# A fused attention and MLP kernel: the order of ScalarE's and VectorE's work at two MLP borders, projection weights loaded by column tiles, and one transpose for all biases

## The diff under test

In the prologue the weights Wq, Wk and Wv come in tiles of 128 columns and all rows, not of 128 rows and all columns, in the order of `T_SEQ`. TensorE transposes a tile into one bank of a ring of four (4 to 7), and makes the part of the first fold that belongs to an inner tile as soon as Wq's and Wk's tile of it are there. It begins with eight transposes of the identity into bank 7. The second fold runs from bank 4, and the transposes of the first x stand ahead of its last tile. The expert biases land in the same tile as the other biases (`bias_rows`), and one transpose makes all 92 columns where there were ten. SyncE issues the first load of x right after the bias loads, and `wk_raw` lies elsewhere for that.

In the MLP the list of ScalarE in round 2 has the GELU "21" ahead of the fifth eviction, the sixth eviction ahead of the conversion of w2, and the eighth at its end, not at the start of round 3; in rounds 10 to 18 conversions of w1 stand elsewhere. The list of VectorE is changed at round 2 (`c` of "12"), at round 17 (`dve_s`), and at round 18 (the third second-layer sum stands two or three operations earlier).

```diff
+        T_SEQ = ((0, 0), (1, 0), (0, 1), (1, 1), (0, 2), (1, 2), (0, 3), (1, 3), (2, 0), (2, 1), (2, 2), (2, 3))
+
+        def load_weight_tile(queue, i, d):
+            dst, landed = raws[i]
+            cols = slice(d * P, (d + 1) * P)
+            queue.dma_start(dst[:, :, cols], square[i][:, :, cols]).then_inc(landed[d], 16)
+
         def pe_prologue(pe):
             pe.wait_ge(ident_ready, 1)
-            for i, (src, landed, bank0) in enumerate(((wq_raw, wq_in, 0), (wk_raw, wk_in, 4), (wv_raw, wv_in, 0))):
-                if i == 2:
-                    pe.wait_ge(wtr_lo, KT)
-                for t in range(KT):
-                    pe.wait_ge(landed[t], 16)
-                    for k in range(KT):
-                        last = nc.tensor.transpose(ps[bank0 + k][:, t * P:(t + 1) * P],
-                                                   src[:, t, k * P:(k + 1) * P], ident[:, :])
-                        if t == KT - 1:
-                            last.then_inc(wtr_mm, 1)
-            for m in range(KT):
+            for _ in range(8):
+                nc.tensor.transpose(ps[7][:, 0:P], ident[:, :], ident[:, :])
+
+            def weight_tile(c):
+                i, d = T_SEQ[c]
+                src, landed = raws[i]
+                pe.wait_ge(landed[d], 16)
+                if c >= 4:
+                    pe.wait_ge(wtr_lo, c - 3)
+                for k in range(KT):
+                    last = nc.tensor.transpose(ps[4 + c % 4][:, k * P:(k + 1) * P], src[:, k, d * P:(d + 1) * P],
+                                               ident[:, :])
+                last.then_inc(wtr_mm, 1)
+
+            def fold_scores(d):
+                pe.wait_ge(wtr_lo, 2 * d + 2)
+                for m in range(KT):
+                    last = mm3(ps[m][:, :], wt_hi[0][:, d, m * P:(m + 1) * P], wt_lo[0][:, d, m * P:(m + 1) * P],
+                               wt_hi[1][:, d, :], wt_lo[1][:, d, :], d == 0, d == KT - 1)
+                    if d == KT - 1:
+                        last.then_inc(fold_mm, 1)
+
+            def fold_values(m):
                 for k in range(KT):
                     if m == 0:
-                        pe.wait_ge(wtr_lo, KT + k + 1)
-                    last = mm3(ps[4 + m][:, :], wt_hi[0][:, k, m * P:(m + 1) * P], wt_lo[0][:, k, m * P:(m + 1) * P],
-                               wt_hi[1][:, k, :], wt_lo[1][:, k, :], k == 0, k == KT - 1)
-                last.then_inc(fold_mm, 1)
-            pe.wait_ge(wtr_lo, 3 * KT)
-            pe.wait_ge(wp_l, 1)
-            for m in range(KT):
-                for k in range(KT):
-                    last = mm3(ps[m][:, :], wt_hi[2][:, k, m * P:(m + 1) * P], wt_lo[2][:, k, m * P:(m + 1) * P],
+                        pe.wait_ge(wtr_lo, 3 * KT)
+                        pe.wait_ge(wp_l, k // 2 + 1)
+                    last = mm3(ps[4 + m][:, :], wt_hi[2][:, k, m * P:(m + 1) * P], wt_lo[2][:, k, m * P:(m + 1) * P],
                                wp_hi[:, k, :], wp_lo[:, k, :], k == 0, k == KT - 1)
                 last.then_inc(fold_mm, 1)
-            pe.wait_ge(fold_lo, 1)
+
+            for c in range(4):
+                weight_tile(c)
+            fold_scores(0)
+            for c in range(4, 8):
+                weight_tile(c)
+            fold_scores(1)
+            for c in range(8, 12):
+                weight_tile(c)
+            fold_scores(2)
+            fold_scores(3)
+            fold_values(0)
+            fold_values(1)
+            pe.wait_ge(fold_lo, KT)
             pe.wait_ge(bias_in, 16 * len(BIAS))
-            nc.tensor.transpose(ps[4][:, 0:NROW], bias_rows[0:NROW, :], ident[0:NROW, 0:NROW])
             pe.wait_ge(bd_in, 16 * B)
-            for b in range(B):
-                last = nc.tensor.transpose(ps[4][:, 64 + MT * b:64 + MT * (b + 1)],
-                                           bd_rows[0:MT, b * P:(b + 1) * P], ident[0:MT, 0:MT])
             pe.wait_ge(bu_in, 16 * B)
-            last = nc.tensor.transpose(ps[4][:, 128:128 + B * KT], bu_rows[0:B * KT, :], ident[0:B * KT, 0:B * KT])
-            last.then_inc(bias_mm, 1)
+            nc.tensor.transpose(ps[3][:, 0:NCOL], bias_rows[0:NCOL, :], ident[0:NCOL, 0:NCOL]).then_inc(bias_mm, 1)
+            fold_values(2)
+            pe_tr(pe, 0)
+            fold_values(KT - 1)
 
         def pe_tr(pe, n, tiles=range(4)):
             pe.wait_ge(x_in, 16 * (n + 1))
             for k in (3, 0, 1, 2) if n == 2 else tiles:
                 if n == 0:
-                    pe.wait_ge(fold_lo, KT + k + 1)
+                    if k == KT - 1:
+                        pe.wait_ge(bias_ready, 3)
...
 
         def pe_y(pe, n):
             b, i = divmod(n, 2)
-            if n == 0:
-                pe.wait_ge(fold_lo, KT)
-                pe.wait_ge(bias_ready, 3)
-            elif n == 2:
...
                     if it == 2:
                         act_evac(act, b, k)
 
-                if it == 3:
-                    act_evac(act, b, 7)
                 new, old = it < QB, 0 <= it - 1 < QB
                 ph, pph = phase_of(it), phase_of(it - 1)
                 flat, border = NQ + 2 <= it < 2 * NQ + 2, it == 2 * NQ + 1
@@ -846,13 +866,13 @@
                 down(0)
                 if border:
                     act_w2(act, b, it - 1)
-                if it == 2:
+                if it in (2, 2 * NQ + 2):
                     act_w1_first(act, b, it + 1, 1)
                 if new and ph != 1 and it != 1:
                     act_gelu(act, b, it, "11")
                 if it == 0:
                     act_gelu(act, b, 1, "11")
-                if 0 < it < QB - 1 and not flat and it != 2:
+                if 0 < it < QB - 1 and not flat and it not in (2, 2 * NQ + 2):
                     act_w1_first(act, b, it + 1, 1)
...
@@ -864,45 +884,58 @@
                 down(3)
                 if it > 1 and new and ph < 2:
                     act_s(act, b, it, 2)
+                if flat and not border:
+                    act_w1_first(act, b, it + 1, 1)
+                if it == 2:
+                    act_gelu(act, b, it - 1, "21")
                 down(4)
-                if flat:
-                    act_w1_first(act, b, it + 1, 1)
+                down(5)
                 if old and pph != 1 and not border:
                     act_w2(act, b, it - 1)
                 if old:
                     if pph == 1:
                         act_c21_copy(act, b, it - 1)
                     else:
-                        act_gelu(act, b, it - 1, "21")
+                        if it != 2:
+                            act_gelu(act, b, it - 1, "21")
                         act_hid(act, b, it - 1, "21")
-                down(5)
+                if border:
+                    act_w1_first(act, b, it + 1, 1)
                 for name in cms_t.get(it, ()):
                     act_t(act, b, 1, name)
                 if new and ph != 1:
                     act_hid(act, b, it, "11")
                 down(6)
+                down(7)
                 if old and pph != 1:
                     act_gelu(act, b, it - 1, "12")
                     act_hid(act, b, it - 1, "12")
 
         def act_prologue(act):
             act.dma_start(exp_i[:, :], row_of(experts)).then_inc(experts_in, 16)
-            act_tiles(act, wtr_mm, 0, 0, lambda k: wt_hi[0][:, k, :], wtr_hi)
-            for (src, n), off in zip(BIAS, offs):
-                act.dma_start(bias_rows[off:off + n // P, :], src.rearrange("(r p) -> r p", p=P)).then_inc(bias_in, 16)
-            act_tiles(act, wtr_mm, KT, 4, lambda k: wt_hi[1][:, k, :], wtr_hi)
-            act_tiles(act, wtr_mm, 2 * KT, 0, lambda k: wt_hi[2][:, k, :], wtr_hi)
+            for c, (i, d) in enumerate(T_SEQ):
+                act.wait_ge(wtr_mm, c + 1)
+                act_copy(wt_hi[i][:, d, :], ps[4 + c % 4][:, :]).then_inc(wtr_hi, 1)
+                if c == 1:
+                    for (src, n), off in zip(BIAS, offs):
+                        act.dma_start(bias_rows[off:off + n // P, :], src.rearrange("(r p) -> r p", p=P)).then_inc(bias_in, 16)
             act.wait_ge(wp_in, 16)
...
@@ -1393,10 +1431,10 @@
                 dve_w1_first(dve, b, it + 1, (0, 1))
                 dve_w1_second(dve, b, it)
                 dve_hid(dve, b, it - 1, "11")
-                dve_s(dve, b, it + 1)
                 dve_c21_pre(dve, b, it - 1)
                 dve_w2(dve, b, it - 1)
                 dve_hid(dve, b, it - 1, "21")
+                dve_s(dve, b, it + 1)
                 dve_s_pre(dve, b, it, 5)
                 dve_s_pre(dve, b, it, 2)
...
@@ -1489,8 +1527,11 @@
                     dve_c(dve, b, it, "11")
                 late = pph == 1 or it == 1
                 if 0 < it < QB - 1 and not late:
-                    dve_w1_first(dve, b, it + 1)
-                if not first_down:
+                    dve_w1_first(dve, b, it + 1, (0, 1) if first_down else (0, 1, 2))
+                if first_down:
+                    down(2)
...
```

(89 more changed lines are left out.)

## What the kernel has to compute

```python
# x: (8, 256, 512) float32, 8 sequences; codes: (8,), stream: (8,) in 0..2
scale = V ** (-0.5)
q = x @ Wq
k = x @ Wk
v = x @ Wv
attn = softmax(einsum('btd,bTd->btT', q, k) * scale, axis=-1)
attn_out = einsum('btT,bTd->btd', attn, v) @ Wp + bp
cms_out = gelu(attn_out @ cW1 + cb1) @ cW2 + cb2 + one_hot(codes, V)[:, None, :]
concat = concatenate([attn_out, cms_out], axis=-1)
modifier = gelu(concat @ mW1 + mb1) @ mW2 + mb2
y = clip(x + cms_out + modifier, 0.0, 1.0)
# an expert of each sequence: Wd, bd, Wu, bu, g, b = tables[stream]
h = y + gelu(y @ Wd + bd) @ Wu + bu
out = (h - mean(h)) * rsqrt(var(h) + 1e-5) * g + b
```

## Baseline

| | |
|---|---|
| median of 3 runs | 1058.91 us (1058.80 to 1058.94) |
| profiled execution | 1058.77 us, span 1057.0 us |
| TensorE busy | 1038.5 us (98%) |
| weight loads of TensorE, overlapped | 867.6 us (82%) |
| VectorE busy | 784.3 us (74%) |
| ScalarE busy | 531.8 us (50%) |
| granted TensorE clock, mean | 0.999 |
| DMA | 101.61 MB, 96 GB/s, 16 engines 27.4% busy with the main queue |

### Its profile

One profiled execution on the slowest core, in us unless ns is written; L12 is line 12 of the kernel. 1 busy time (PEld: TensorE's weight loads), 2 busy tenths in 40 slices (PEclk: granted clock), 3 DMA queues, 4 the chain that ended last, 5 costly groups with the idle time before them and its releaser, 6 DMA issues. The chain is left out here.

```text
span 1057.0 us, 13881 instructions
## 1 busy us (share of the span) xinstructions
PE 1038.5 (98%) x4922; PEld 867.6 (82%) x4922; DVE 784.3 (74%) x1363; ACT 531.8 (50%) x970; POOL 7.5 (1%) x18
## 2 busy tenths in 40 slices
PE   8999999999999999999999999999999999999997
PEld 7889878888888778888889887888888887888886
DVE  4436966776588888787766796677757888887798
ACT  4425874544255443433575387544435544334357
POOL 0000000000000000000000000000000000000001
PEclk9999999999999999999999999999999999999999
DMA  5600121120133233210844222311004322423142
GB/s 192 241 8 20 60 81 40 48 73 21 60 129 130 100 124 116 99 61 12 312 154 120 80 80 80 120 41 68 32 21 159 140 77 103 143 102 116 40 160 80
DMA packets 54718, 101.61 MB, mean 96 GB/s; under 512 B 3102, under 2 KB 31866, under 8 KB 50810
## 3 DMA queue, kind: packets, MB, share of 16 engines
q1 hardware_dynamic: 54560, 100.70, 27.4%
q10 hardware_dynamic: 90, 0.02, 0.0%
HBM read 79.74 MB, written 20.97 MB: 95 GB/s over the span
## 5 line engine op out<-in xcount | busy, mean ns | idle before, releaser
L221 PE MATMUL bank<-hid_hi,w_lo 128*128 128x512 f32 x512 | 200.5, 392 | 6.3 <-DVE acc L1105 2.6
L657 ACT ACTIVATE sbc<-sbc,bias 128x512 f32<-128x512 f32 x112 | 81.0, 725 | 245.7 <-DVE sbc L1080 184.7
L222 PE MATMUL bank<-hid_hi,w_hi 128*128 128x512 f32 x512 | 199.3, 389 | 0.0
L223 PE MATMUL bank<-hid_lo,w_hi 128*128 128x512 f32 x512 | 199.3, 389 | 0.0
L1105 DVE TENSOR_TENSOR acc<-bank,acc 128x512 f32<-128x512 f32 x224 | 153.8, 687 | 55.0 <-PE bank L223 54.8
L221 PE MATMUL bank<-ta_hi,w_lo 128*128 128x512 f32 x448 | 174.8, 390 | 0.0
L223 PE MATMUL bank<-ta_lo,w_hi 128*128 128x512 f32 x448 | 174.4, 389 | 0.0
L222 PE MATMUL bank<-ta_hi,w_hi 128*128 128x512 f32 x448 | 174.3, 389 | 0.0
L1080 DVE TENSOR_TENSOR sbc<-bank,sbc 128x512 f32<-128x512 f32 x144 | 98.1, 686 | 40.0 <-PE bank L223 39.8
L566 ACT ACTIVATE sbc<-bank 128x512 f32<-128x512 f32 x112 | 66.4, 595 | 113.3 <-PE bank L223 113.1
L221 PEld LDWEIGHTS bank<-hid_hi,w_lo 128*128 128x128 f32 x512 | 96.1, 188 | 30.6 <-issue 6.3
(11 more groups left out here) (227 smaller groups left out, 1545.5 us busy)
## 6 DMA issues: line engine op xcount, KB each, us to landing
w_raw<-in_L_cond_mW SPq DMA_DIRECT2D x48, 512.0 KB, 3.4
w_raw<-in_L_cond_cW SPq DMA_DIRECT2D x32, 512.0 KB, 4.4
pre_d<-sbc SPq DMA_DIRECT2D x10, 1024.0 KB, 3.9
sbc<-pre_d SPq DMA_DIRECT2D x10, 1024.0 KB, 7.3
x_raw<-in_x SPq DMA_DIRECT2D x4, 1024.0 KB, 6.2
e_raw<-in_L_cond_W_down SPq DMA_DIRECT2D x8, 512.0 KB, 5.6
e_raw<-in_L_cond_W_up SPq DMA_DIRECT2D x8, 512.0 KB, 4.2
out<-acc SPq DMA_DIRECT2D x16, 256.0 KB, 2.1
```

Of the source, the lines that this page charges most:

```text
L221: nc.tensor.matmul(dst, w_l, a_h, start=start, stop=False, **kw)
L222: nc.tensor.matmul(dst, w_h, a_h, start=False, stop=False, **kw)
L223: return nc.tensor.matmul(dst, w_h, a_l, start=False, stop=stop, **kw)
L657: nc.scalar.activation(dst, dst, ACT.Gelu, **kw).then_inc(g_done[key], 1)
```

## Expected

The prediction took TensorE to bound the kernel nearly everywhere; 5.4 us from the MLP borders plus 2.2 us from the prologue made 7.6 us, giving 1051.3 us, between 1048.5 and 1055.5 us.

## Timing with the edit

The kernel needs nearly the same time, 0.21% less.

The changed kernel takes 1056.72 us (median of 20 runs, 1054.90 to 1057.90) against 1058.76 us before (20 runs, 1058.18 to 1059.39): 2.0 us less, a ratio of 0.9979 (95% interval 0.9972 to 0.9985). It is faster by 0.2%, outside the range that was given. Its runs lie over 3.0 us, those of the kernel before over 1.2 us.

A forecast was written before the change was run, and what follows sets the result against it.

The forecast's parts named there:

- the three waits that TensorE showed at the borders: MLP borders, per batch: 1.3 us for a VectorE sum, 1.1 us ScalarE eviction, 0.6 us hid_lo; 5.4 of 6.1 us back.
- the forecast's notion: MLP borders: the awaited instruction goes ahead of conversions that nothing needs yet; 5.4 us expected back.
- items that come late in their turn: MLP borders: some of what is pushed back may be late, so 5.4 us expected of 6.1 us.
- 2.2 us were forecast: Prologue: y starts at 35.4 us instead of 37.63 us, 2.2 us gained.
- The price of a packet: Prologue weight loads: 34 ns for 512 bytes, extrapolated from 79 ns for 1,730 and 64 ns for 1,310 bytes.
- The feared case: Prologue rival: 512-byte packets cost 64 ns, y starts 8.9 us late, kernel takes 1061.7 us; chance of slower 0.04.
- the last tile: Prologue: twelfth weight tile lands at about 16 us, transposed at 16.8 us; 18.6 us of chain follow it before y.
- The single bias transpose: Prologue: one transpose removes about 0.7 us of small ones, 0.65 us for eight of them.
- the idle time before the first y product: Prologue: moving the transposes of x ahead of the last fold removes a pause of 0.19 us.

The follow-up runs named there:

- 2 KB packets: The changed kernel with weight tiles loaded as rows, each packet 2 KB, not 512 bytes, so the folded matrices are not the reference's; 1054.38 us (5 runs).

## Afterwards

### Why the prediction was wrong, and where it was right

**The main cause: at the borders of the MLP most of the freed time is taken back a few products later, by the next items of the same lists.** The forecast added up the three waits that TensorE showed at the borders (1.3, 1.1 and 0.6 us in each of two batches, 6.1 us) and took 5.4 us of them as gain. With the new lists of the MLP alone, on the old prologue, the kernel went from 1058.72 to 1057.62 us: 1.1 us. This is the step that failed. The named waits shrank: the 1.1 us for ScalarE went, the 1.3 us for VectorE's third sum became 0.24 us, and of the 0.6 us for hid_lo 0.4 were left. Matched product by product, the changed kernel wins 5.3 us there and loses 3.8 us again. At the border of round 18 TensorE came to the next sum with a lead 1.1 us larger, and VectorE had moved that one by only 0.2 us (381.33 to 381.12 us); a wait of 0.86 us stands there now. In round 3 0.7 us of the 1.4 us won at ScalarE's evictions go again: TensorE comes 1.7 us earlier than before, and VectorE's sum only 0.5 us.

```profile
154.12 0.68 DVE L1105 TENSOR_TENSOR acc<-bank,acc 128x512 f32<-128x512 f32 x1
```

```profile
153.61 0.68 DVE L1138 TENSOR_TENSOR acc<-bank,acc 128x512 f32<-128x512 f32 x1
```

(The first line is before the change, the second after it.) VectorE's list of round 3 starts on a hidden tile that ScalarE, busy without a pause from 141.6 us on, delivers 0.2 us later than before. This is read from the lists; no run changed round 3 alone.

**At round 18 it is the order.** With all of VectorE's work left in and two more sums put ahead of work that is not due before the next round, the waits for sums fell from 2.6 to 0.8 us over the span, and the matched products gained 1.9 us more and kept them. That kernel took 1053.18 us, 3.5 us less than the changed one. Only 1.9 us of that are shown to be the order: the execution with the trace took 1055.19 us, and the three shorter ones have none. So the forecast's notion, that the awaited item must stand ahead of conversions nobody needs yet, was right; it was applied to one sum where three in a row stood too late. Taking work off VectorE instead, two subtractions of 0.68 us, left a wait of 0.74 us one sum further on, where VectorE had idled 1.73 us for ScalarE; some 0.5 us of that came from the zeros that ScalarE wrote in place of the subtractions, so this does not show how much the load would be worth by itself. The forecast did allow 0.7 us for items that come late in their turn; it was about 5 us (6.1 less 1.1).

**A lead is kept where all engines share it, and lost where TensorE has it alone.** With the new prologue and the old lists the lead was 2.0 us at the start of y and 2.1 us at the end: VectorE's third sum of round 18 also came 2.1 us earlier, and TensorE waited 1.3 us for it as before. With the new lists but this sum back in its old place, TensorE came to it 1.4 us earlier than in the kernel before and VectorE only 0.7 us. TensorE waited 2.0 us and not 1.3, its granted clock fell to 0.50 right behind that in both batches, and this execution took 1061.23 us (median of ten 1058.87, from 1056.25 to 1061.60).

**The prologue: the size was right in one set of runs, for a partly wrong reason.** 2.2 us were forecast, by weight tiles of 512-byte packets that land every 1.1 us and let part of the fold run early. With the new prologue alone the kernel took 1056.70 against 1058.72 us, 2.0 us less. The price of a packet was near: the forecast extrapolated 34 ns, and between 3 and 12 us of the changed kernel 4877 packets took 96.1% of the time of 16 DMA engines, 28 ns each (packets, MB, share):

```profile
q1 hardware_dynamic: 4877, 2.42, 96.1%
```

The feared case, that small packets cost as much as large ones and delay y by 9 us, did not come: the transposes of Wv, the last to land, ran without a wait. But the time was not set by the last tile. TensorE now depends on the second tile of Wq, for which it paused 0.3 to 1.8 us in these runs, and on its own pace at that point, which the forecast took as full. Four transposes took 1.11 us up to 9.6 us in the profiled run of the changed kernel and 0.60 us later; where the full pace was there before 7 us and stayed, y started at 35.2 to 35.7 us, and where it came at 10.7 us, at 37.3 us, hardly ahead of the 37.6 us before. With the pause filled by eight idle transposes the kernel took 1055.00 us, 4.0 us less than the kernel before beside it. The kernel before had a slow start too, at little cost: in another execution of its prologue the sixteen transposes of Wk took 2.27 and not 3.08 us, but y began only 0.2 us earlier, as TensorE then waited 0.6 us for VectorE.

**The small terms.** The single bias transpose took 0.24 us, where eight of the ten before took 0.65 us, and the idle time before the first y product is gone, both as forecast.

**What stays open.** Alone the two parts gave 1.1 and 2.0 us, together 2.0 and not 3.1. The traces do not show the parts in each other's way: the new lists gained 1.2 us behind the start of y with the old prologue, and 1.5, 1.6 and 1.6 us in three kernels with both, where the prologue's lead was 0.4, 2.2 (pause filled) and 2.5 us (2 KB packets). So the missing 1.1 us is most likely lead of the prologue, which gave 0.4 us in the profiled run of the changed kernel and 2.0 us in that of the prologue alone. Why it was mostly small in twenty executions of the one and mostly large in ten of the other was not settled.

### What to carry to other kernels

A wait at a border is worth at most what the engine named behind it gains on its next items too: before counting a wait as won, follow the list of that engine for the next four or five hand-offs and see whether they come earlier by as much. Sort the list by when each result is read, all of it, and not only the one item that shows a wait. Match the products of two traces as well as their lists of waits; here the lists showed 2.7 us of waits less at the borders, and the products 1.5 us of lead won there. Where work is moved into the first microseconds, look whether the engine runs at full pace there, and try to keep it busy through short pauses: here the filled pause went with a spread of 0.9 us in five executions, where it had been 3.0 us in twenty.

### What the runs showed of the hardware

The granted clock of TensorE has two levels here, 1.00 (2.4 GHz) and 0.50 (1.2 GHz), and in two kernels it fell behind pauses of 1.6 and 2.0 us. With VectorE's third sum put back, TensorE paused 2.0 us up to 379.7 us, and the clock was 0.50 from 380 to 383 us. With VectorE's list reordered, it was up early in the prologue, TensorE paused 1.58 us up to 7.3 us, and the windows of that run show it fall:

```profile
5.50:8.80 3.30, 1.49 (x11) 1.05 (x10) 1.54 (x3) 1.30 (x3) 0.00 (x0) 1.00 1.12 310
8.90:12.20 3.30, 3.30 (x9) 2.60 (x8) 1.09 (x2) 0.56 (x1) 0.00 (x0) 0.50 1.16 291
12.30:20.00 7.70, 7.70 (x52) 6.85 (x51) 3.73 (x7) 3.94 (x8) 0.00 (x0) 1.00 0.54 174
```

In the middle one products started 0.43 us apart (9.34, 9.77, 10.19 us), at full clock 0.23 us apart. The waits of 1.3 us in the kernel before were not followed by a fall. The record of the clock begins only with its first rise; the windows print 1.00 for the time before, and the pace has to be read from the duration of like instructions.

The moment of that first rise was not the same in two executions of the same prologue: 5.6 us with the new prologue alone, 10.7 us in the changed kernel, with transposes of the identity from 1.6 us on in both. The Trainium skill, page "TensorE: Matmul & The Clock Gate", section "Part 1: The HAM clock gate", says that the number of matmuls before the rise varies from run to run of one kernel; these traces agree, with 16 transposes ahead of the full pace in the one, and 24 transposes and three products of the fold in the other. Together with a pause of 1.0 and of 1.8 us ahead of the second tile of Wq it made 1.6 us of difference in the start of y (35.7 and 37.3 us).
